# The filter's bias: one-row matmuls on TensorE, or an addition by VectorE in the PSUM bank

**Profiler page.** How to read it: one execution, slowest core, us unless ns; L and a number is a source line. 1 busy time by engine, 2 the same in 40 slices (tenths; PEclk the granted TensorE clock), 3 DMA queues, 4 the chain that set the end, 5 groups by cost and what they waited for, 6 DMA issues and landing times.

```text
span 871.8 us, 12288 instructions; the slowest of 8 cores (864.7 to 871.8 us)
## 1 busy us (share of the span) xinstructions
PE 798.7 (92%) x3538; PEld 337.1 (39%) x3609; DVE 526.8 (60%) x496; ACT 575.3 (66%) x593; POOL 209.3 (24%) x339
## 2 busy tenths in 40 slices
PE   0399999999499999999999999999999999999875
PEld 0144444443144344434444444444444444444331
DVE  2043379986695245555756575666765667566674
ACT  2045100004399789899988888989888898888412
POOL 4043100000000013520322333223322223221343
PEclk9789999999699999999999999999999999999988
DMA  9997494453550000070121011110111011111043
GB/s 179 188 236 176 63 179 79 80 80 69 191 194 1 1 1 1 5 142 1 41 56 37 26 37 46 40 38 25 37 37 49 25 38 37 40 46 36 25 107 111
DMA packets 81844, 60.99 MB, mean 70 GB/s; under 512 B 68979, under 2 KB 71156, under 8 KB 80756
## 3 DMA queue, kind: packets, MB, share of 16 engines
q1 hardware_dynamic: 76230, 51.43, 23.5%
q0 software_dynamic: 5552, 8.78, 6.7%
HBM read 43.82 MB, written 8.39 MB: 60 GB/s over the span
## 4 chain that ended last, share of the span: by engine, by line
PE 88%; DMA 6%; DVE 3%; issue 1%; ACT 1%; POOL 0%; SPq 0%; DVEq 0%; POOLq 0%; ACTq 0%
PE psA L593 26%; PE psB L612 25%; PE psB L549 9%; PE psA L549 9%; PE psB L665 5%; PE psB L637 5%; PE psB L458 4%; DMA U<-hr 4%; PE psA L665 1%; PE psB L669 1%; PE psA L637 1%; PE psB L460 1%; DMA x1g<-wim 1%; DMA xs<-x 1%; DVE rec L805 0%
## 5 line engine op out<-in xcount | busy, mean ns | idle before, releaser
L946 ACT ACTIVATE xs<-psA 128x1024 bf16<-128x1024 f32 x512 | 514.3, 1023 | 187.8 <-PE psA L593 172.8
L805 DVE RECIPROCAL rec<-psB 64x512 f32<-64x512 f32 x64 | 214.7, 3355 | 155.5 <-PE psB L612 154.6
L593 PE MATMUL psA<-hr,U 128*128 128x512 bf16 x1004 | 301.8, 381 | 3.4 <-issue 0.9
L612 PE MATMUL psB<-xs,U 128*128 128x512 bf16 x1003 | 301.8, 381 | 0.9
L612 PEld LDWEIGHTS psB<-xs,U 128*128 128x128 bf16 x1024 | 99.8, 98 | 122.5 <-issue 3.0
L593 PEld LDWEIGHTS psA<-hr,U 128*128 128x128 bf16 x1024 | 89.3, 97 | 139.6 <-issue 57.2
L549 PE MATMUL psA<-W,U 128*128 128x512 bf16 x377 | 90.2, 397 | 36.8 <-DMA U<-hr 36.4
L325 POOL TENSOR_SCALAR vv<-mv 128x1 f32<-128x1 f32 x64 | 16.7, 261 | 339.0 <-DVE mv L716 338.7
L348 POOL COPY hr<-U 64x512 bf16<-64x512 bf16 x64 | 39.6, 619 | 213.5 <-PE psA L593 134.5
L549 PE MATMUL psB<-W,U 128*128 128x512 bf16 x376 | 84.4, 379 | 0.4
L549 PEld LDWEIGHTS psA<-W,U 128*128 128x128 bf16 x384 | 38.7, 101 | 86.0 <-issue 44.1
(11 more groups left out here) (125 smaller groups left out, 512.4 us busy)
## 6 DMA issues: line engine op xcount, KB each, us to landing
xs<-x SPq DMA_DIRECT2D x32, 512.0 KB, 4.6
out<-x1g SPq DMA_DIRECT2D x15, 512.0 KB, 2.6
xs<-wrm SPq DMA_DIRECT2D x4, 1024.0 KB, 6.6
x1g<-wim SPq DMA_DIRECT2D x4, 1024.0 KB, 5.8
W<-wvt POOLq DMA_DIRECT2D x2, 1024.0 KB, 21.3
W<-wkpt POOLq DMA_DIRECT2D x1, 2048.0 KB, 25.3
W<-wqpt POOLq DMA_DIRECT2D x1, 2048.0 KB, 19.2
W<-wot POOLq DMA_DIRECT2D x1, 2048.0 KB, 15.8
```

Of the source, the lines that this page charges most:

```text
L593: ins = e.matmul(ps[:, 512 * k:512 * k + 512], U1[:, T * (h // 2) + 128 * kt:T * (h // 2) + 128 * kt + 128], qz[:, QG * (hc % NB):QG * (hc ...
L612: ins = e.matmul(pv, U2[:, o:o + 128], PT[:, 1024 * (i % NB) + 512 * k:1024 * (i % NB) + 512 * k + 512], start=(kt == 0), stop=(kt == NT - 1))
L805: e.reciprocal(rec[o:o + 64, :], pv[l:l + 64, :]).then_inc(v_rc, 1)
L946: e.activation(slot(PT, i, NB), pss_of(i), AF.Exp, scale=0.125).then_inc(a_exp, 1)
```

**Starting point.**

| | before |
|---|---|
| median of 3 runs | 872.5 us (872.14 to 872.73) |
| profiled execution, its own time | 873.29 us |
| its span, slowest core (core 4) | 871.8 us |
| spans of the cores | 864.7 to 871.8 us |
| TensorE busy | 798.7 us (92%) |
| ScalarE busy | 575.3 us (66%) |
| VectorE busy | 526.8 us (60%) |
| GpSimd busy | 209.3 us (24%) |
| in 407.5 to 840 us: TensorE / ScalarE / VectorE busy | 424.34 / 365.04 / 280.69 of 432.50 us |
| filter matmuls, L665, found in the trace | 249 of 256 |
| bias matmuls, L669 | 32 |
| chain that ended last, TensorE's share | 88% |

**Computes.**

```python
x = L0_attn_x                                   # (8, 2048, 1024) float32
x = x + _layernorm(attention(_layernorm(x)))    # 16 heads of 64, rope on q and k, softmax over 2048 keys, Wo
x = x + _layernorm(ffn(_layernorm(x)))

def ffn(x, w_freq_real, w_freq_imag, bias):
    y = real(ifft(fft(x) @ w))                  # linear: equals x @ M
    return y + bias                             # bias has 1024 numbers
```

**Modification.** For the first three query groups (12 tiles) the filter's accumulation has 8 matmuls per half and ends with the eighth; the two one-row matmuls per tile that add the bias are left out, and a tile's filter has 16 matmuls in its 12 steps instead of 18. VectorE adds the bias, now loaded into all 128 partitions, to the 128x1024 tile in `ps3` before it takes the statistics. The last query group keeps the one-row matmuls.

```diff
-    bias_h = H("biasrow", [1, D])
+    bias_h = H("biasrows", [128, D])
...
-    qz, biasb, onesb = hr[:, 0:2048], hr[0:1, 2048:3072], hr[0:1, 3072:3200]
+    qz, biasb, onesb = hr[:, 0:2048], hr[:, 2048:3072], hr[0:1, 3072:3200]
...
         def ffn_part(n, m):
             qg, tc = n // TCQ, n % TCQ
-            ps, ng, kc = ps_tail(qg, tc), m // (NC + 1), m % (NC + 1)
+            nk = NC + 1 if qg == LASTQ else NC
+            ps, ng, kc = ps_tail(qg, tc), m // nk, m % nk
...
-                if n == 0:
+                if n == TCQ * LASTQ:
                     e.wait_ge(d_bias, 16)
                     e.wait_ge(d_ones, 16)
+                if n == 0:
                     e.wait_ge(g_m, 21)
...
-                               start=(kc == 0), stop=False)
+                               start=(kc == 0), stop=(kc == nk - 1))
             else:
                 ins = e.matmul(half, onesb, biasb[0:1, 512 * ng:512 * ng + 512],
                                start=False, stop=True)
-            if m == 17:
+            if m == 2 * nk - 1:
                 ins.then_inc(t_ff, 1)
...
         def behind(s):
...
-                for m in range(18 * u // 12, 18 * (u + 1) // 12):
+                for m in range(16 * u // 12, 16 * (u + 1) // 12):
                     ffn_part(n, m)
...
         def after_ffn(n):                      # VectorE
             qg, tc = n // TCQ, n % TCQ
             m = ln_of(4, n)
             e.wait_ge(t_ff, n + 1)
+            if n == 0:
+                e.wait_ge(d_bias, 16)
+            e.tensor_tensor(ps_tail(qg, tc), ps_tail(qg, tc), biasb, ALU.add).then_inc(v_bias, 1)
+            e.wait_ge(v_bias, n + 1)
             ln_stats(m, ps_tail(qg, tc))
             e.wait_ge(g_rstd, m + 1)
             e.wait_ge(g_h2, n + 1)
             e.scalar_tensor_tensor(x1l(n), ps_tail(qg, tc), sl1(rstd, m), x1l(n),
                                    ALU.mult, ALU.add).then_inc(v_fin, 1)
```

More of the change, by code:

```diff
@@ L133, in build @@
     v_rc, v_ot, v_x1, v_fin, v_last = S("v_rc"), S("v_ot"), S("v_x1"), S("v_fin"), S("v_last")
+    v_bias = S("v_bias")
     a_m = S("a_m")
@@ L979, in make_inmaps @@
         ct=ct, st=st, crow=crow, wrm=wrm, wim=wim, wrd=wrd, wid=wid, wro=wro, wio=wio,
-        biasrow=np.ascontiguousarray(ins["L0_ffn_bias"][phi].reshape(1, D)),
+        biasrows=np.ascontiguousarray(np.broadcast_to(ins["L0_ffn_bias"][phi], (128, D))),
         cost=cosTt, sint=sinTt, ones128=ones128)
```

**Outcome.** About level: a run takes 0.45% more time than it did.

| | before | after |
|---|---|---|
| median | 872.32 us (6 runs, beside the kernel after) | 876.17 us |
| ratio after / before | | 1.0045, 95% interval 1.0034 to 1.0056 |
| profiled execution, its own time | 873.29 us | 876.0 us |
| its span, slowest core | 871.8 us (core 4) | 874.2 us (core 2) |

The kernel became 0.45% slower, 3.9 us. The forecast was 877.2 us, with 873.5 to 880.5 us as its range. One of the six runs of each kernel was far slower (970.3 us before, 1003.9 us after, the latter with a granted clock of 0.83 to 0.84 on one die instead of 0.98), and the ratio leaves both out.

The account below looks back on a forecast made before the run. TensorE was taken to bound the steps that carry portions, ScalarE the four without. Eleven tiles losing 5.6 us and the twelfth gaining 0.9 us made 4.7 us more: 877.2 us, range 873.5 to 880.5 us.

Parts of the forecast that it names:

- the steps that carry portions: Steps where TensorE's matmuls follow each other every 0.216 us and ScalarE has idle time; in the four others ScalarE sets the pace.
- the second term: The tile's second bias matmul, which ends the phase: ScalarE idles 0.48 us there before its next exponential.
- The first term: The tile's first bias matmul: two starts 0.63 us apart where 0.22 us would do, so it costs 0.41 us.
- The slack ahead of v_fin's waiter: Between VectorE's residual addition ending at 592.63 and TensorE's next phase starting at 592.92: under 0.3 us.
- A tile loses 0.92 - 0.41 = 0.5 us: TensorE's next phase starts 0.92 us late behind VectorE's addition, less 0.41 us for the first bias matmul removed.
- The twelfth tile gains: No phase behind the twelfth tile waits on v_fin, so it gains 0.9 us.
- The forecast's way to a faster kernel: Slack in most phases' waits keeps stalls well under 0.9 us: 862 us without stall, about 869 with half; faster 0.13.

**Why the prediction was right.**

The main cause of the result, 3.9 us slower, is a stall: VectorE's addition of the bias lies between the end of a tile's filter and the signal v_fin, on which TensorE waits before it writes the shared banks again. It makes v_fin 1.3 us later, counted from the filter's last matmul, and TensorE waits on it 11 times, 12.8 us in all, where it waited not once before. The matmuls taken away give back less: their removal alone makes the kernel 9.75 us faster, the addition alone 13.3 us slower. With the addition put behind the signal, and VectorE doing as much work as after the change, the kernel took 861.5 us, against 876.2 us with the addition ahead of it (the kernel before took 871.6 and 872.3 us beside them).

Point by point:

- TensorE bounds the steps that carry portions, so that taking its work away shows in the time: right. With the bias matmuls out and no addition the kernel took 861.9 us, beside 871.6 us before. The forecast for that case was 862 us.
- Each tile's two bias matmuls cost 0.9 us (0.41 us for the first, 0.48 us for the second): nearly right, the second term in part by luck. With the matmuls out a filter phase (from a tile's first filter matmul to the first matmul of the phase behind it) got 0.84 us shorter, 18.48 to 17.64 us. The first term was read from the distance between two starts and holds. The second was read from ScalarE's idle 0.48 us. With the matmul gone 0.27 us of this idle time are still there, while the run of exponentials begins 0.43 us earlier after the last of the other filter matmuls. That 0.48 lies near 0.43 isn't because the one measures the other.
- The addition takes 1.28 us and 0.17 us pass before the statistics start, about 1.4 us: right. The trace shows 1.23 us and the same 0.17 us. The Trainium skill, page "VectorE: DVE Perf Modes", section "The perf-mode tier table", has an addition of two tensors at its slowest tier when one is in PSUM, with 2,293 ns for 2,048 elements at that tier; half of it, an estimate of 1.15 us for 1,024, is 0.08 us under the 1.23 us measured.
- The slack ahead of v_fin's waiter is under 0.3 us, so nearly the whole addition becomes a stall: right. v_fin to the next phase was 0.29 us before and is 0.15 us where TensorE waits, so the true slack was 0.14 us. With the addition put on top of the kernel before, and nothing taken away, a phase got 1.20 us longer and the kernel 884.9 us.
- A tile loses 0.92 - 0.41 = 0.5 us, eleven of them 5.6 us: right in kind, a little large. A filter phase got 18.94 - 18.48 = 0.46 us longer, and the stretch between the first and the twelfth v_fin 5.07 us, which is 0.5 us less than forecast. The next phase starts 0.87 us later after the last filter matmul with 128 rows (6.19 us against 5.32), not 0.92. The forecast let VectorE begin 0.56 us after that matmul, as for the statistics, where the addition begins 0.48 us after it. It took 1.42 us for the addition and the pause behind it instead of 1.40. It let TensorE start 0.10 us after v_fin instead of 0.15. The three errors make 0.05 us per tile.
- The twelfth tile gains, since nothing behind it waits: right. The stretches before the first and after the twelfth v_fin are together 0.67 us shorter (37.98 + 43.86 against 37.32 + 45.19 us), where 0.9 us was forecast. With the 5.07 us between them the traces give 4.4 us more, the forecast was 4.7, and the medians differ by 3.9 us, with 3.0 to 4.9 us as the interval.
- The forecast's way to a faster kernel, that most phases have slack: didn't happen. From v_fin to the next phase there were 0.28 to 0.30 us in every one of the 11 phases, so the one stretch that was read stood for all. This could have been read beforehand from the starts of the other phases; the forecast took it from one.

The two parts nearly add up: 9.75 us off for the removal and 13.3 us on for the addition make 3.6 us, beside 3.9 us measured. Per filter phase they make 1.20 - 0.84 = 0.36 us, where 0.46 us was measured. The missing 0.10 us is slack: 0.14 us in the kernel before, it is 0.04 us once the matmuls are out, so that the addition costs 1.30 us per phase there and not 1.20.

**What to carry to other kernels.**

A unit of work moved off the busiest engine is not gone: ask whether its new place lies between that engine's own output and the signal it waits for to reuse the buffer, and compare the added time with the slack at that signal (0.14 us here, against 1.3 us by which the signal came later), not with the idle share of the engine that takes the work (VectorE was idle 40% of the span). An addition of the same length one instruction later, behind the signal, cost nothing measurable; here it gives another sum, since the bias must be in before the statistics, so it shows the price of the place and is no way to keep the gain. A wait that the profile of before doesn't list can still be 0.1 us away: take the distance from the signal to its waiter's start, and compare it with that distance where the waiter really waits.

**What the runs showed of the hardware.**

- A matmul of one row (1x128 weights, 512 columns) set between matmuls of 128 rows costs about twice what one of 128 rows costs. Where 0.43 us lie between the starts around one with 128 rows, 0.63 us lie around one with a single row, in 226 of the 256 bias matmuls on the eight cores: it holds the stream 0.41 us instead of 0.22. A filter phase with two of them is 0.42 us longer. The Trainium skill, page "TensorE: Matmul & The Clock Gate", section "Why this matters for your kernels", in the row on small-K matmuls (K is the number of rows), has a single matmul with K=32 take the same time as with K=128. As a price in a stream of full ones, this case's rows differ for K=1: they show 0.1 us more on each side. The Trainium skill, page "TensorEngine Tiling (Array Packing)", section "Key Properties", says that changing the tiling mode drains TensorE. Whether a one-row matmul is such a change, and whether the gaps come from it, no run shows, only that they go when the shape is the same. Here the 128-row form of the bias matmul, with the same sum, made the kernel 0.85% faster (864.1 us).
- VectorE's work on a bank begins at different times after the start of the bank's last matmul: the statistics 0.56 us after it in eleven of twelve tiles, the addition 0.48 to 0.49 us after it in ten of twelve (core 4 of the kernels before and after).
- From v_fin to the start of a matmul that waits for it there are 0.15 us, in each of the stalls whose first matmul is in the trace.
- A stall of TensorE of 1.3 us in the stretch that it bounds was a loss of 1.3 us here: ScalarE's 1.35 us gap follows within 1 us, and none of it is made up in the 12 steps behind (a filter phase without it 17.64 us, with it 18.94 us). The granted clock read 1.00 of 2.4 GHz from 407.5 to 700 us and 0.99 from there to 840 us, with the stalls as without them.
